# A second attention layer with a longer distance between scores, transposes and value products, and its first projections moved between slots

## The edit

The transposes stand three slots behind their scores and the value products four; probabilities get ten places, so VectorE's bias still waits for a transpose that TensorE does two slots ahead. Two tiles of the ranking, w0 and w1, are packed to their used columns, which makes the room. For the first batch, only the projections of four pairs and two of the four decay products stay ahead of slot 0; the others are fills of slots 0 to 6. ScalarE drains the first transposes ahead of its second square root. The output product comes one slot later.

```diff
-            PR = 8
+            PR = 10
+            TURN_LAG = 3
+            PV_LAG = 4
+            WOFF = [OFF[i] + PAD * i for i in range(NT)]
...
-            OUT_AFTER = 12
+            OUT_AFTER = 13
...
-                if l in V_LATE:
+                if b == 0:
+                    if l < 4:
+                        out += [("q", 0, 4 + l), ("k", 0, 4 + l)]
+                    if l < 2:
+                        out.append(("dec", 0, 2 + l))
+                    if 4 <= l < 7:
+                        out += [("v", 0, 2 * l - 6), ("v", 0, 2 * l - 5)]
+                elif l in V_LATE:
                     out.append(("v", b, 2 + V_LATE.index(l)))
...
-            FIRST = [("x", 0, 0), ("q", 0, 0), ("k", 0, 0)]
-            for i in range(NT):
-                FIRST += [("rs", 0, i)]
-            for i in range(NT):
-                FIRST += [("dec", 0, i), ("q", 0, i + 1), ("k", 0, i + 1)]
-            for p in range(NT + 1, PAIRS):
+            FIRST = [("x", 0, 0), ("q", 0, 0), ("k", 0, 0)] + [("rs", 0, i) for i in range(NT)] + [("dec", 0, 0)]
+            for p in range(1, 4):
                 FIRST += [("q", 0, p), ("k", 0, p)]
-            FIRST += [("v", 0, 0), ("v", 0, 1)]
+            FIRST += [("dec", 0, 1), ("v", 0, 0), ("v", 0, 1)]
...
-                w0 = sbt("w0", [P, NT, N + 8])
-                w1 = sbt("w1", [P, NT, N + 8])
+                w0 = sbt("w0", [P, TOT + PAD * NT])
+                w1 = sbt("w1", [P, TOT + PAD * NT])
...
-                        if 2 <= n < NS + 2:
-                            pe_turn(pe, n - 2)
-                        if 3 <= n < NS + 3:
-                            pe_pv(pe, n - 3)
+                        if TURN_LAG <= n < NS + TURN_LAG:
+                            pe_turn(pe, n - TURN_LAG)
+                        if PV_LAG <= n < NS + PV_LAG:
+                            pe_pv(pe, n - PV_LAG)
...
-                    if n >= 4:
-                        dve.wait_ge(turned, 2 * (n - 4) + h + 1)
+                    if 2 * n >= PR:
+                        dve.wait_ge(turned, 2 * n - PR + h + 1)
...
                     act_root(act, 0, slice(0, NT))
+                    act_drain(act, FIRST[0])
                     act_root(act, 1, slice(NT, T))
-                    for use in FIRST:
+                    for use in FIRST[1:]:
...
-                        if 2 <= n < NS + 2:
+                        if TURN_LAG <= n < NS + TURN_LAG:
                             for h in range(2):
-                                act_copy(act, n - 2, h)
-                        if n >= 7 and (n - 7) % 4 == 0 and (n - 7) // 4 < NS // 4:
-                            act_out(act, (n - 7) // 4)
+                                act_copy(act, n - TURN_LAG, h)
+                        m = n - PV_LAG - 4
+                        if m >= 0 and m % 4 == 0 and m // 4 < NS // 4:
+                            act_out(act, m // 4)
```

More of the change, by code:

```diff
@@ L930, in dve_drain @@
                             dve.wait_ge(adj_ready, (b - 1) * NT + j + 1)
-                        ins = dve.scalar_tensor_tensor(out=w0[:, j, 0:K], in0=bank[:, 0:K], scalar=-1.0,
+                        ins = dve.scalar_tensor_tensor(out=w0[:, WOFF[j]:WOFF[j] + K], in0=bank[:, 0:K], scalar=-1.0,
                                                        in1=causal[:, N - K:N], op0=ALU.mult, op1=ALU.add)
@@ L953, in dve_rank @@
                     r, take = divmod(k, 2)
-                    W = P * (i + 1) + PAD
+                    cols = slice(WOFF[i], WOFF[i] + P * (i + 1) + PAD)
                     src = w0 if r == 0 else w1
@@ L962, in dve_rank @@
                     if take:
-                        dve.match_replace(out=w1[:, i, 0:W], in_to_replace=top[:, i, :], in_values=src[:, i, 0:W],
+                        dve.match_replace(out=w1[:, cols], in_to_replace=top[:, i, :], in_values=src[:, cols],
                                           imm_value=TAKEN).then_inc(ranked, 1)
                     else:
-                        dve.max(top[:, i, :], src[:, i, 0:W]).then_inc(ranked, 1)
+                        dve.max(top[:, i, :], src[:, cols]).then_inc(ranked, 1)
                 def dve_bias(dve, n, h):
@@ L986, in dve_program @@
                     for i in range(NT):
-                        K = P * (i + 1)
-                        dve.memset(w0[:, i, K:K + PAD], SENTINEL).then_inc(preset, 1)
+                        K = WOFF[i] + P * (i + 1)
+                        dve.memset(w0[:, K:K + PAD], SENTINEL).then_inc(preset, 1)
                     dve.wait_ge(preset, NT)
@@ L1085, in pool_penalty @@
                     K = P * (i + 1)
+                    cols = slice(WOFF[i], WOFF[i] + K)
                     pool.wait_ge(ranked, (t + 1) * PER_TILE)
-                    pool.tensor_scalar(w1[:, i, 0:K], w1[:, i, 0:K], TAKEN / 2, MASKED, ALU.is_gt,
+                    pool.tensor_scalar(w1[:, cols], w1[:, cols], TAKEN / 2, MASKED, ALU.is_gt,
                                        ALU.mult).then_inc(pen_step, 1)
                     pool.wait_ge(pen_step, 2 * t + 1)
-                    blk = w1[:, i, P * i:P * (i + 1)]
+                    blk = w1[:, WOFF[i] + P * i:WOFF[i] + K]
                     pool.tensor_tensor(blk, blk, notdiag[:], ALU.mult).then_inc(pen_step, 1)
@@ L1094, in pool_penalty @@
                         pool.wait_ge(biased, 2 * ((b - 1) * SLOTS1 + (i + 1) * PAIRS))
-                    pool.tensor_tensor(adj[:, OFF[i]:OFF[i] + K], w1[:, i, 0:K], w0[:, i, 0:K],
+                    pool.tensor_tensor(adj[:, OFF[i]:OFF[i] + K], w1[:, cols], w0[:, cols],
                                        ALU.subtract).then_inc(adj_ready, 1)
```

## The computation

```python
att = jnp.einsum('bhqd,bhkd->bhqk', q, k) * (1.0 / math.sqrt(hd))     # 16 heads of 64
att = jnp.where(causal[None, None], att, neg_inf)
S = jnp.maximum(att[:, 0], 0.0)                    # head 0 alone
S = jnp.where(keepS[None], S, 0.0)                 # not column 0, not the diagonal
S_shifted = jnp.roll(S, 1, axis=-2).at[:, 0, :].set(0.0)
FF = jnp.cumsum(S_shifted, axis=-2)
att = att - FF[:, None]
# each row keeps the columns of its memory_budget - 1 smallest FF (at most i + 1), and the diagonal
att = jnp.where(keep[:, None], att, neg_inf)
y = jax.nn.softmax(att, axis=-1) @ v
y = y.transpose(0, 2, 1, 3).reshape(B, T, H * hd)
y = y @ W_proj.T + b_proj
```

## The kernel as it stood

| | |
|---|---|
| median of three runs | 1154.94 us |
| profiled execution, its span | 1154.76 us, 1153.0 us |
| PE busy (whole span) | 986.4 us, 86% |
| DVE busy | 775.1 us, 67% |
| ACT busy | 643.5 us, 56% |
| POOL busy | 488.8 us, 42% |
| first and last start of the slots' scores (L846) | 534.5 and 1010.0 us |

### One profiled run, no edit

The page is one execution under the profiler, slowest core; times in us unless marked ns, Lnnn a source line. Parts: engine busy times, 40 slices in busy tenths (PEclk is TensorE's granted clock), DMA queues, the critical chain, the costliest instruction groups (busy, mean ns, idle before and its releaser), DMA issues. The chain is left out here.

```text
span 1153.0 us, 20107 instructions
## 1 busy us (share of the span) xinstructions
PE 986.4 (86%) x6024; PEld 615.2 (53%) x6024; DVE 775.1 (67%) x2421; ACT 643.5 (56%) x1418; POOL 488.8 (42%) x590
## 2 busy tenths in 40 slices
PE   3999999967999999868998989898998988861596
PEld 1444444436888888733454545555455544551485
DVE  4577767728989988855885977588676887343021
ACT  1366566534777777614665657655665566540253
POOL 3033232211222222111566756765567667733154
PEclk9999999966999999958899999999899989885698
DMA  3000000007000000000000000000000000004640
GB/s 84 1 2 1 1 1 1 2 14 234 20 18 18 27 18 9 1 0 1 2 1 1 1 1 2 1 2 1 2 1 1 1 1 2 1 1 147 229 135 13
DMA packets 23415, 28.80 MB, mean 25 GB/s; under 512 B 3340, under 2 KB 19729, under 8 KB 23328
## 3 DMA queue, kind: packets, MB, share of 16 engines
q1 hardware_dynamic: 21168, 24.53, 6.9%
q0 software_dynamic: 1728, 3.17, 0.8%
q10 hardware_dynamic: 432, 0.01, 0.0%
HBM read 20.57 MB, written 8.04 MB: 25 GB/s over the span
## 5 line engine op out<-in xcount | busy, mean ns | idle before, releaser
L1104 POOL TENSOR_SCALAR probs<-probs,rinv 128x128 f32<-128x128 f32 (+3 forms) x256 | 274.7, 1086 | 177.9 <-DVE rinv L983 177.8
L1051 ACT ACTIVATE pt<-psum 128x128 f32<-128x128 f32 (+3 forms) x256 | 104.0, 437 | 163.1 <-PE psum L856 162.1
L977 DVE CUSTOM_DVE_ANT_0 probs<-psum,adj 128x128 f32<-128x128 f32 (+3 forms) x256 | 122.2, 478 | 77.7 <-PE psum L846 61.7
L1042 ACT ACTIVATE probs<-probs,rowmin 128x128 f32<-128x128 f32 (+3 forms) x256 | 141.0, 558 | 10.6 <-DVE rowmin L977 10.6
L856 PE MATMUL psum<-ident,probs 128*128 128x128 f32 x640 | 114.6, 300 | 36.0 <-POOL probs L1104 35.6
L856 PEld LDWEIGHTS psum<-ident,probs 128*128 128x128 f32 x640 | 71.1, 146 | 110.8 <-POOL probs L1104 83.2
L535 ACT ACTIVATE pT<-psum 128x1024 f32<-128x1024 f32 (+3 forms) x128 | 89.9, 702 | 65.5 <-PE psum L365 63.9
L846 PE MATMUL psum<-k_sb,q_sb 64*128 64x256 f32 (+3 forms) x512 | 118.5, 517 | 7.6 <-DVE rowmin L977 7.5
L474 DVE TENSOR_REDUCE top<-psum 128x2 f32<-128x256 f32 (+3 forms) x128 | 101.9, 817 | 24.9 <-PE psum L353 24.7
L966 DVE MAX8 top<-w 128x8 f32<-128x131 f32 (+3 forms) x208 | 103.1, 496 | 4.6
L872 PE MATMUL psum<-pt,v_sb 128*64 128x128 f32 x1280 | 103.1, 292 | 0.0
(11 more groups left out here) (242 smaller groups left out, 1945.0 us busy)
## 6 DMA issues: line engine op xcount, KB each, us to landing
s_wb<-in_w_all SPq DMA_DIRECT2D x15, 514.5 KB, 4.3
sorted_x<-blank SPq DMA_DIRECT2D x1, 3870.0 KB, 20.4
s_xg<-sorted_x SPq DMA_DIRECT2D x15, 258.0 KB, 5.7
m_w1s<-in_w SPq DMA_DIRECT2D x16, 128.0 KB, 2.0
m_w2s<-in_w SPq DMA_DIRECT2D x16, 128.0 KB, 2.2
x_tok<-in_x SPq DMA_DIRECT2D x4, 256.0 KB, 4.0
bv<-in_b_v SPq DMA_DIRECT2D x1, 512.0 KB, 4.6
wq<-in_wq SPq DMA_DIRECT2D x1, 512.0 KB, 4.3
```

What stands on the lines that cost most here:

```text
L977: dve.tensor_tensor_reduce(probs[:, k, 0:K], s_bank[h][:, 0:K], adj[:, OFF[i]:OFF[i] + K], 1.0, FLOOR, ALU.add, ALU.min, rowmin[:, k:k + 1 ...
L1042: act.activation(probs[:, k, 0:K], probs[:, k, 0:K], ACT.Exp, bias=rowmin[:, k:k + 1], scale=-1.0, accum_out=rsum[:, k:k + 1]).then_inc(ex ...
L1051: act.activation(pt[:, (2 * n + h) % 4, 0:K], t_bank[h][:, 0:K], ACT.Copy).then_inc(pt_ready, 1)
L1104: pool.tensor_scalar(probs[:, k, 0:K], probs[:, k, 0:K], rinv[:, k:k + 1], None, ALU.mult).then_inc(normed, 1)
```

## A guess before measuring

TensorE was taken to set the pace, its idle time and lost clock bounding the gain at about 12 us per batch. 28 us from changes of tile plus 11 us from the start made 39 us: 1,155 to 1,116 us, range 1,098 to 1,134.

## Measured

New time over old: 0.9475, so faster.

The changed kernel takes 1094.19 us (median of four runs, 1093.12 to 1096.54), the kernel before 1155.1 us in the same comparison: ratio 0.9475, 95% interval 0.9445 to 0.9504. The gain is 61 us, 5.3%.

A forecast was written before the change was run, and what follows sets the result against it.

The forecast's parts named there:

- TensorE sets the pace and can win back at most about 12 us a batch: About 490 to 1,020 us: TensorE's 8.5 us idle and some 3.5 us of lost clock bound each batch's gain.
- At the widest change of tile 3 to 4 us come back: Slot to 749.60 us lasts 7.0 us, one of that width about 3; transposes three slots behind save 3 to 4 us.
- The 3.17 us given as TensorE's wait: In the 7.0 us slot, TensorE was said to wait 3.17 us with its transposes while GpSimd builds the penalty.
- 2 us on average, fifteen times, 28 us in all: Changes of tile: 2 us average gain, fifteen times, about 30 us, less 2 us for waits on the penalty itself.
- The longer lag adds nothing at the end: End of the kernel: no added time from the longer lag, as GpSimd's normalisations finish last anyway.
- The start comes about 15 us sooner, 4 us are given back, 11 us kept: First scores start about 15 us sooner with projections and decay products moved behind; 4 us lost between narrow slots, 11 kept.
- The bias still waits for the penalty: Rival, changes of tile: penalty, not transposes, ends the stall, and moved projections cancel the early start; about 1,158 us; no separate chance.

## Afterwards

### Why the prediction was wrong

**The main cause of the 61 us.** Three quarters come from the longer distance between scores and transposes: with it alone, and the old start, the kernel took 1110.09 us, 45.9 us less than the 1155.96 us of the kernel before in the same comparison. It pays because TensorE, which does its work in the order of its program, used to stop at transposes whose probabilities GpSimd had not scaled yet. GpSimd was late with its scalings for two reasons: it builds each tile's penalty (three instructions ahead of the tile's bias) in between them, and the scalings of wide tiles take long themselves. In the last three of the four batches the matmuls of the transposes waited 26.3 us for GpSimd before and not at all after, and those batches went from 349.1 to 315.0 us. Taking GpSimd's work away in the old order shows the same: with its penalty cut to 8 columns from the second batch on, the three batches took 327.2 us; with its scalings cut too, 311.8 us, about what they took with the longer distance and the same penalty cut, 308.7 us. The remaining quarter is the earlier start: put on top of the longer distance it took the kernel from 1110.09 to 1094.19 us, 15.9 us, and alone to 1139.02 us, 16.9 us less than before.

**"TensorE sets the pace and can win back at most about 12 us a batch."** Near enough for the two full batches in the middle, which won 10.5 and 12.5 us and then ran at a granted clock of 1.00 with TensorE busy for 108.4 of 111.2 us. The bound was read from one stretch of 120 us: 8.5 us idle and a clock of 0.97. The same sum over the first and the last batch gives about 22 and 20 us (an estimate from their idle time, 13.2 and 13.3 us, and their clock of 0.92); with the longer distance alone they won 9.5 and 11.2 us.

**"At the widest change of tile 3 to 4 us come back."** Right: one slot's scores to the next took 7.0 us there before and 3.66 us after, with GpSimd's three penalty instructions still between the same scalings. The 3.17 us given as TensorE's wait were those of its weight loads; the matmuls waited 2.35 and 0.67 us.

**"2 us on average, fifteen times, 28 us in all."** This is the step that failed: with the longer distance alone, the stretch from the first bias to the last fell from 475.6 to 432.0 us, 43.6 us. The term counted nothing but one wait on the penalty at each change of tile, and that wait is the smaller part. Cutting the penalty to 8 columns gained 21.9 us in the last three batches in the old order, 1.8 us for each of their twelve tiles, but 6.3 us with the longer distance, which thus hides about 15.6 us of it. With the penalty cut in both orders the longer distance still gained 18.5 us there (327.2 to 308.7 us), and for this the sum had nothing.

Most of that second part is GpSimd's scalings. In the third batch, with the penalty cut, cutting the scalings too took the old order from 115.2 to 110.5 us, and the longer distance from 115.2 to 110.0. One such place is the step from 512 to 128 columns: the last wide slots take GpSimd 3.1 us each to scale, while TensorE's slots have already narrowed. The second step of the narrow tile, from one bias to the next, took 3.9 to 4.1 us before and 2.5 us after, though the third then grew from 2.9 to 3.5 us. The rest is spread over the slots, above all those of 128 and 512 columns.

The term also priced a wait at little more than its length. After the 7.0 us slot of the kernel before, the next scores ran 2.08 us for 1.13, and the granted clock was 0.61 in the stretch from 745 to 752 us, after 1.00 in that from 734 to 745 us. In the two full batches, whose clock went from 0.97 and 0.94 to 1.00, faster matmuls are 12.5 of the 23.0 us gained. All of this lay within the 12 us bound, which the sum then used only in part: 28 us for four batches is 7 us each.

The Trainium skill, TensorE: Matmul & The Clock Gate, section "Part 1: The HAM clock gate", says of the clock: "the default state is throttled, and activity releases the throttle." These traces agree: the half pace of 745 to 752 us stands behind the long wait of the kernel before, and in the two full batches it goes with the waits.

**"The longer lag adds nothing at the end."** Right: from the last bias to the end of the program it took 142.2 us before and 140.5 us after.

**"The start comes about 15 us sooner, 4 us are given back, 11 us kept."** The mechanism was right and the size too small. From the opening transposes to the first scores it took 42.75 us before and 21.85 us after, 20.9 us less. Returned in the first batch were 3.7 us (120.75 us with the new start, 117.0 with the old one and the same lags), as forecast. The start is worth 15.9 us on top of the longer lags. The work moved away, two decay products and four pairs of projections, had held TensorE for about 12.5 us (an estimate from its timeline), and the wait for ScalarE's first drain fell from 3.03 to 0.69 us: nearly the 15 us of the forecast. What the sum left out is the wait on the ranking, 1.8 us shorter, and the clock: the granted clock of the stretch ahead of the first scores rose from 0.71 to 0.83, and the score products ahead of the decay products took 2.69 us for 4.60. What raised it there, the earlier drain or the shorter wait on the ranking, was not tried apart.

**"The bias still waits for the penalty" (the way to the other side).** The wait is real, 2.53 us of VectorE at the widest change of tile after the change, but TensorE feels 0.92 us of it, as it has older transposes and value products to do. Over the last three batches the scores' wait for the bias grew from 2.5 to 12.3 us, the largest wait that is left. All of the penalty still costs 6.3 us there: that is what its cut to 8 columns gains with the longer distance, in a single run.

**The later output product** was left out of the sum. One slot later in the old order, and nothing else changed, gave 1154.52 us, ratio 0.9965 (0.9941 to 0.9989), so there it is worth next to nothing; in the new order it was not tried apart.

### What to carry to other kernels

Where an engine that works in the order of its program takes results from a slower helper, add up everything that the helper does between two of them, also what is left from a wider stage just behind, and set the distance to that; average load says little (GpSimd was busy for 80 of 122 us a batch and still held up TensorE). When a change removes waits all along a stage, take the stage's whole idle time and lost clock as the bound, and ask what would stop it from being won back, rather than forecast from the one wait that was looked at in detail; here the two full batches nearly reached that bound, and the first and last won about half of it. Making the helper's work tiny, in the old order and in the new, shows how much of a loss is the helper's and how much of it the change hides.

### What was not expected

With the waits gone, the two full batches repeat to within 0.01 us (111.20 and 111.21 us, both at a granted clock of 1.00), where before the same two differed by 2.1 us (121.66 and 123.73): the work was the same, so the spread came with the waits and the clock. And a scaling of 8 columns still took GpSimd 306 ns where one of 512 took 1,564 ns, so its work could be made small but not nothing.
